# Conv weights issued at the W1 signs, conv strips added last, and W1 summed in other parts

**Profile.** How to read it: one execution, slowest core, us unless ns; L and a number is a source line. 1 busy time by engine, 2 the same in 40 slices (tenths; PEclk the granted TensorE clock), 3 DMA queues, 4 the chain that set the end, 5 groups by cost and what they waited for, 6 DMA issues and landing times.

```text
span 152.4 us, 1951 instructions; the slowest of 8 cores (147.8 to 152.4 us)
## 1 busy us (share of the span) xinstructions
PE 134.3 (88%) x716; PEld 68.6 (45%) x716; DVE 105.0 (69%) x208; ACT 85.1 (56%) x142; POOL 43.6 (29%) x35
## 2 busy tenths in 40 slices
PE   1009899899999994999999999999999999999990
PEld 1006599344444531244444554444444444444690
DVE  0379896997799975798999739677888759310110
ACT  3004786389977999866914968776777700000000
POOL 3005999999980000000000000000000000897000
PEclk9999999999999999599999999999999999999999
DMA  4899999999999734000000000000000000005611
GB/s 105 248 311 303 341 322 352 331 318 318 329 347 333 262 110 176 0 0 0 4 0 0 0 0 0 6 0 0 0 0 0 0 4 0 0 1 220 261 43 30
DMA packets 5387, 19.35 MB, mean 127 GB/s; under 512 B 609, under 2 KB 865, under 8 KB 4482
## 3 DMA queue, kind: packets, MB, share of 16 engines
q1 hardware_dynamic: 5378, 19.22, 38.4%
HBM read 17.12 MB, written 2.10 MB: 126 GB/s over the span
## 4 chain that ended last, share of the span: by engine, by line
PE 66%; DVE 15%; DMA 9%; ACT 7%; issue 1%; SPq 0%
PE ph L720 21%; PE po L746 14%; PE ph L733 10%; PE po L733 10%; DMA w_raw<-conv_w 5%; DMA consts_xs<-memory_rows 4%; PE ps L691 3%; DVE w_q L495 3%; PE po L819 3%; DVE bn L420 3%; DVE h_parts L507 3%; ACT w_q L317 2%; ACT h_parts L356 2%; ACT h L360 2%; DVE x L454 2%; PE ps L819 2%
## 5 line engine op out<-in xcount | busy, mean ns | idle before, releaser
L720 PE MATMUL ph<-xt_hi,w_q 128*128 128x512 f16 x128 | 48.5, 379 | 0.7 <-DVE w_q L495 0.7
L720 PE MATMUL ph<-xt_lo,w_q 128*128 128x512 f16 x128 | 48.5, 379 | 0.0
L283 POOL TENSOR_SCALAR w_q<-w_raw 128x512 f16<-128x512 f32 x16 | 32.2, 2041 | 10.8 <-DMA w_raw<-w 10.8
L289 POOL TENSOR_TENSOR x<-x,b_all 128x512 f32<-128x512 f32 x8 | 9.8, 1268 | 84.8 <-DVE b_all L657 84.8
L507 DVE TENSOR_TENSOR h_parts<-h,h_parts 128x512 f16<-128x512 f32 x32 | 22.7, 716 | 10.5 <-ACT h L360 10.5
L356 ACT ACTIVATE h_parts<-ph,b_s 128x512 f16<-128x512 f32 x32 | 22.6, 705 | 11.7 <-PE ph L720 11.7
L360 ACT ACTIVATE h<-ph,b_s 128x512 f32<-128x512 f32 x32 | 22.6, 705 | 0.0
L746 PE MATMUL po<-w_q,h_parts 128*128 128x512 f16 x96 | 21.1, 379 | 0.0
L691 PE MATMUL ps<-ident 128*128 128x256 f16 x72 | 12.3, 326 | 9.2 <-DVE x L454 9.2
L720 PEld LDWEIGHTS ph<-xt_hi,w_q 128*128 128x128 f16 x128 | 12.6, 98 | 15.8 <-issue 1.1
L720 PEld LDWEIGHTS ph<-xt_lo,w_q 128*128 128x128 f16 x128 | 12.5, 98 | 14.6
(11 more groups left out here) (75 smaller groups left out, 128.2 us busy)
## 6 DMA issues: line engine op xcount, KB each, us to landing
w_raw<-w SPq DMA_DIRECT2D x8, 512.0 KB, 14.1
w_raw<-conv_w SPq DMA_DIRECT2D x4, 1024.0 KB, 11.7
w_raw<-w SPq DMA_DIRECT2D x3, 1024.0 KB, 19.4
x<-x_rows SPq DMA_DIRECT2D x4, 512.0 KB, 15.7
out_rows<-x SPq DMA_DIRECT2D x7, 256.0 KB, 2.1
consts_xs<-memory_rows SPq DMA_DIRECT2D x3, 512.0 KB, 19.8
w_raw<-w SPq DMA_DIRECT2D x4, 256.0 KB, 15.9
consts_xs<-memory_first_rows SPq DMA_DIRECT2D x1, 528.0 KB, 4.8
```

Source lines behind the costliest of these rows:

```text
L283: nc.gpsimd.tensor_scalar(w1_q[:, c, :], w1_raw[:, c, :], 0.0, SIGN_SIZE, ALU.is_ge, ALU.subtract).then_inc(w1_signs_made, 1)
L720: last = nc.tensor.matmul(z_bank(g, c)[:, :], w1_q[:, c, k * P:(k + 1) * P], part[:, k, :], start=(k == 0 and part is xt_hi), stop=(k == C ...
```

**Starting point.**

| what | before |
|---|---|
| median of 3 runs | 153.34 us (152.38 to 153.44) |
| the profiled execution, its time | 154.21 us |
| its span, core 0, the slowest | 152.4 us, granted clock 0.989 |
| core 6 | 151.9 us, granted clock 0.996 |
| core 1 | 148.4 us, granted clock 1.000 |
| busy on core 0: TensorE, VectorE, ScalarE, GpSimd | 134.3, 105.0, 85.1, 43.6 us |
| TensorE waits for conv weights: core 0, core 6, core 1 | 2.2, 1.6, none |

**Task.**

```python
xn = layernorm(x)                        # (4, 2048, 512)
# memory = [conv half | short half], 1024 rows each
compression = conv1d(short[:, :77], conv_w, stride=4) + conv_b
new_short = concat([short[:, 77:], ctx])
new_conv  = concat([low[:, 19:], compression])
x = x + concat([new_conv, new_short])    # built from xn, ctx is not normalised
Wq = clip(round(W / (mean(|W|) + 1e-5)), -1, 1)       # for W1 and W2
h = relu(layernorm(x) @ Wq1.T + b1)      # 512 -> 2048
x = x + h @ Wq2.T + b2                   # 2048 -> 512
```

**Change tried.** The four loads of conv weights wait for the signs of the W1 tiles (the first also for the total of |W1|) instead of for the quantised tiles. The conv input rows are normalised two layer-1 tiles earlier and transposed after tile 11 instead of 13. VectorE adds the four strips of the convolution's result only ahead of the last row tile of group 1. ScalarE moves group 0's rows among its W2 tiles. W1 arrives in 9 parts, one of four tiles; VectorE sums parts 5, 6 and 7 (tiles 12 to 14); there are 18 fillers instead of 30; the first W1 tile is quantised in three cuts. The first memory load is 32 columns wider.

```diff
-W1_PARTS = (2, 2, 2, 2, 2, 2, 1, 1, 1, 1)
+W1_PARTS = (2, 2, 2, 2, 4, 1, 1, 1, 1)
-DVE_PARTS = ((6, 8), (3, 4))
+DVE_PARTS = ((5, 6, 7), (3, 4))
-W1_SUM_WARM = (0, 0, 0, 8, 8, 6, 3, 3, 2, 0)
+W1_SUM_WARM = (0, 0, 0, 10, 0, 5, 3, 0, 0)
+W1_FIRST_CUTS = ((0, 1), (1, 2), (2, CD))
+CONV_TURN_AT = 11
+W2_SIDES_AFTER = (13, 15)
-C_ALL = 32
+C_ALL = 64
...
             for k in range(CD):
-                sp.wait_ge(w1_quant, (k + 1) * RATE)
+                if k == 0:
+                    sp.wait_ge(total_ready, 1)
+                sp.wait_ge(w1_signs_made, (k + 1) * RATE)
                 sp.dma_start(conv_wt[:, k * RATE:(k + 1) * RATE, :].rearrange("p r d -> p (r d)"), conv_w[k]).then_inc(
                     conv_w_loaded[k], DMA)
...
-                if c == 7:
+                if c == 4:
                     root(0, CONV, CONV + 1, 2 * T + 1)
-                if c == CF - 3:
+                if c == CONV_TURN_AT + 1:
                     act.wait_ge(conv_turned, 1)
...
-                if c >= CF - 2:
-                    side_w2(c - (CF - 2))
+                if c in W2_SIDES_AFTER:
+                    side_w2(W2_SIDES_AFTER.index(c))
...
-                if c == 7:
+                if c == 5:
                     root(0, T, 2 * T, 3 * T + 1)
-                if c == 12:
+                if c == 13:
                     root(1, T, 2 * T, 4 * T + 1)
-            for t in range(T):
-                move(0, t)
+                if 6 <= c < 6 + T:
+                    move(0, c - 6)
...
-            quantise_w1(0, slice(0, DH)).then_inc(w1_half_quant, 1)
-            quantise_w1(0, slice(DH, D)).then_inc(w1_quant, 1)
+            for first, end in W1_FIRST_CUTS:
+                quantise_w1(0, slice(first * P, end * P)).then_inc(w1_first_quant, 1)
...
-            after(link(add_memory(1, T - 1)))
+            added = link(add_memory(1, T - 1))
             for t in range(T):
+                if t == T - 1:
+                    more_w2(1)
+                    sum_conv()
+                    after(added)
...
             for c in range(CF):
                 layer1(0, c)
-                if c == 11:
+                if c == CONV_TURN_AT:
                     w2_total()
-                if c == CF - 3:
-                    pe.wait_ge(conv_norm, 1)
...
+                    turn_conv()
+            conv()
```

More of the change, by code:

```diff
@@ L51 @@
 WARM_TURN = 3
-W1_SUM_ORDER = (0, 1, 2, 3, 4, 5, 6, 7, 8, 9)
-W1_SUM_WARM = (0, 0, 0, 8, 8, 6, 3, 3, 2, 0)
+W1_SUM_WARM = (0, 0, 0, 10, 0, 5, 3, 0, 0)
+W1_FIRST_CUTS = ((0, 1), (1, 2), (2, CD))
+CONV_TURN_AT = 11
+W2_SIDES_AFTER = (13, 15)
 TILE_ORDER = (2, 3, 0, 1)
@@ L180, in xattn_ffn_program @@
         w2_sides_made = sem("w2_sides_made")
-        w1_half_quant = sem("w1_half_quant")
+        w1_first_quant = sem("w1_first_quant")
         w1_quant = sem("w1_quant")
@@ L388, in _ @@
                                          ACT.Copy).then_inc(conv_t_ready, 1)
-                if c >= CF - 2:
-                    side_w2(c - (CF - 2))
-            for c in range(2, CF):
+                if c in W2_SIDES_AFTER:
+                    side_w2(W2_SIDES_AFTER.index(c))
+            for c in range(len(W2_SIDES_AFTER), CF):
                 side_w2(c)
-                if c == 7:
+                if c == 5:
                     root(0, T, 2 * T, 3 * T + 1)
-                if c == 12:
+                if c == 13:
                     root(1, T, 2 * T, 4 * T + 1)
-            for t in range(T):
-                move(0, t)
+                if 6 <= c < 6 + T:
+                    move(0, c - 6)
             for t in range(T):
@@ L529, in _ @@
             memory_scales(0, 1)
+            link(nc.vector.tensor_scalar(b1_over[:, :], b1, -B1_CAP, 0.0, ALU.add, ALU.max))
+            after(link(nc.vector.tensor_scalar(b1_s[:, :], b1, B1_CAP, -B1_CAP, ALU.min, ALU.max)))
+            nc.vector.tensor_scalar(b1_s[:, :], b1_s[:, :], SCALE, None, ALU.mult).then_inc(b1_capped, 1)
             for t in range(T + 2):
@@ L548, in _ @@
                 abs_sum_w1(j)
-            link(nc.vector.tensor_scalar(b1_over[:, :], b1, -B1_CAP, 0.0, ALU.add, ALU.max))
-            after(link(nc.vector.tensor_scalar(b1_s[:, :], b1, B1_CAP, -B1_CAP, ALU.min, ALU.max)))
-            nc.vector.tensor_scalar(b1_s[:, :], b1_s[:, :], SCALE, None, ALU.mult).then_inc(b1_capped, 1)
             dve.wait_ge(total_ready, 1)
-            quantise_w1(0, slice(0, DH)).then_inc(w1_half_quant, 1)
-            quantise_w1(0, slice(DH, D)).then_inc(w1_quant, 1)
+            for first, end in W1_FIRST_CUTS:
+                quantise_w1(0, slice(first * P, end * P)).then_inc(w1_first_quant, 1)
             for c in range(1, WQ_LEAD):
@@ L569, in _ @@
                     quantise_w1(c + WQ_LEAD).then_inc(w1_quant, 1)
-                if c == 6:
+                if c == 3:
                     dve.wait_ge(windows_loaded, DMA)
                     variance(0, CONV, stats(0, CONV, conv_rows[:, :]))
-                elif c == 8:
+                elif c == 6:
                     inverse_root(0, CONV, CONV + 1, 3)
@@ L588, in _, with sum_conv @@
                     minus_threshold(1)
[L589 to L598, removed]
+            more_w2(len(W2_SIDES_AFTER))
+            def sum_conv():
+                dve.wait_ge(conv_done, 1)
+                dve.wait_ge(conv_bias_loaded, DMA)
+                so_far = conv_bias[COMP_AT:P, :]
+                for r in reversed(range(RATE)):
+                    if r < RATE - 1:
+                        dve.wait_ge(conv_summed, RATE - 1 - r)
+                    nc.vector.tensor_tensor(conv_sum[COMP_AT:P, :], ps[1][r * STRIP:(r + 1) * STRIP, :], so_far,
+                                            ALU.add).then_inc(conv_summed, 1)
+                    so_far = conv_sum[COMP_AT:P, :]
             for j in range(HALVES):
@@ L614, in _ @@
                 more_w2(1)
-            after(link(add_memory(1, T - 1)))
[L617 to L620, removed]
-            for t in range(T):
+            added = link(add_memory(1, T - 1))
+            for t in range(T):
+                if t == T - 1:
+                    more_w2(1)
+                    sum_conv()
+                    after(added)
+                    dve.wait_ge(conv_summed, RATE)
+                    comp_rows = x1[COMP_AT:P, 1, T - 1, :]
+                    nc.vector.scalar_tensor_tensor(comp_rows, conv_sum[COMP_AT:P, :],
+                                                   consts[COMP_AT:P, C_COMP:C_COMP + 1], comp_rows, ALU.mult,
+                                                   ALU.add).then_inc(x1_made, 1)
                 dve.wait_ge(x1_made, T + t + 1)
@@ L626, in _ @@
                 last = made
-                more_w2(1)
+                if t < T - 1:
+                    more_w2(1)
             variance(1, 2 * T - 1, last)
@@ L678, in w1_threshold @@
                 last = nc.tensor.matmul(po[0][:, 0:1], thr_units[:, :], wsum[:, 0, j:j + 1], start=False,
-                                        stop=(j == W1_SUM_ORDER[-1]))
-                if j == W1_SUM_ORDER[-1]:
+                                        stop=(j == len(W1_PARTS) - 1))
+                if j == len(W1_PARTS) - 1:
                     last.then_inc(total_ready, 1)
@@ L709, in layer1 @@
                     pe.wait_ge(xt_ready, (g + 1) * T)
-                    if g == 0:
-                        pe.wait_ge(w1_half_quant, 1)
                 elif g == 0:
-                    pe.wait_ge(w1_quant, c + 1)
+                    pe.wait_ge(w1_quant, c)
                 for k in range(CD):
-                    if n == 0 and k == CD // 2:
-                        pe.wait_ge(w1_quant, 1)
+                    if n == 0:
+                        for piece, (first, _) in enumerate(W1_FIRST_CUTS):
+                            if first == k:
+                                pe.wait_ge(w1_first_quant, piece + 1)
                     for part in (xt_hi, xt_lo):
@@ L728, in layer2_first @@
                 if c == 0:
-                    pe.wait_ge(h32_ready, CF)
+                    pe.wait_ge(h32_ready, CF - MM1_BANKS + MM2_BANKS)
                 for t in TILE_ORDER:
@@ L762, in _, with turn_conv, conv @@
                 warm_up(WARM_TURN)
-            for j, count in zip(W1_SUM_ORDER, W1_SUM_WARM):
+            for j, count in enumerate(W1_SUM_WARM):
                 w1_threshold(j)
                 warm_up(count)
+            def turn_conv():
+                pe.wait_ge(conv_norm, 1)
+                for k in range(CD):
+                    last = nc.tensor.transpose(ps[0][:, k * P:(k + 1) * P], conv_rows[:, k * P:(k + 1) * P], ident[:, :])
+                last.then_inc(conv_turned, 1)
+            def conv():
+                pe.wait_ge(conv_t_ready, 1)
+                for k in range(CD):
+                    pe.wait_ge(conv_w_loaded[k], DMA)
+                    for r in range(RATE):
+                        last = nc.tensor.matmul(ps[1][r * STRIP:(r + 1) * STRIP, :],
```

(9 more changed lines are left out.)

**Outcome.** New time over old: 0.9918, so faster.

The changed kernel takes 152.21 us (median of 20 runs) against 153.30 us; the ratio is 0.9918 with a 95% interval of 0.9890 to 0.9946. It is faster by 0.8%, 1.1 us, where 3.2 us were forecast, and it lies inside "within 1%". Executions over 1.5% above the fastest of their kernel, or with one die over 1% longer at a lower clock, are left out of the ratios and of the counts further down.

The account below looks back on a forecast made before the run. TensorE was taken to bound the kernel. Core 0 gains 1.1 + 3.75 = 4.85 us, core 1 only 1.1; the slowest core lies near 149 us, gain near 3.2 of 153.34. Forecast 150.1 us, range 148.3 to 152.6.

Parts of the forecast that it names:

- the last one: Whole kernel: after core 0 gains 4.85 us and core 1 1.1 us, the slowest core lies near 149 us, gain near 3.2 us.
- the early issue of the conv weights: Between the layers: the last conv-weight load goes out at 45.1 us instead of 53.44, 8.3 us earlier, saving 3.75 us on core 0.
- the wait between the layers: Convolution, core 0: TensorE runs 24 conv matmuls from 55.84 us, stands for about 2.15 us and resumes at 60.77 us.
- should land before TensorE wants it: Convolution, core 0: the conv weights issued 8.3 us earlier arrive before TensorE needs them, part of the 3.75 us saving.
- the drop of 1.6 us behind it: Start of layer 2, core 0: eight matmuls take 3.34 us against 1.73 us at the later pace, a clock drop costing 1.6 us.
- The start: Ahead of layer 1: 18 fillers instead of 30 bring the total near 25.5 us instead of 26.6, with a smaller first cut; 1.1 us.
- the way to a slower result: TensorE idles, clock drops at layer 1's start (1.6 us), conv wait stays, layer 2 waits for W2: 155 us; slower by over 1% 0.05.

**Why the prediction was right about the sign and wrong about the size.**

The forecast was 150.1 us (148.3 to 152.6) with a chance of 0.80 of faster by over 1%. The measured median is 152.21 us against 153.30, 0.8% faster. The step that made the size wrong is the last one: the slowest core was put near 149 us from the delays of one profiled core, and it was 150.3 us in the mean. Point by point:

- **What made it faster: the early issue of the conv weights.** Alone, with nothing else changed, it took 152.53 us, ratio 0.9913, against 0.9918 for the whole change. The mean slowest core fell from 151.7 to 150.5 us with it, in executions on one chip. That the wait between the layers bounds the slow cores, and that this load nearly ends it, was right.
- **A wrong reason with nearly the right size: a load issued 8.3 us earlier "should land before TensorE wants it", worth 3.75 us on core 0.** The issue came 6.3 us earlier there (47.1 instead of 53.4 us) and the weights landed 2.1 us earlier (58.7 instead of 60.7), still 0.25 us too late; over the eight cores they landed 0.6 us earlier in the mean (59.0 to 58.4). Before, the transfers ran dry near 53 us (25 GB/s) and the last load then landed 7.3 us after its issue. Early, the same load stands in line behind 300 to 325 GB/s of earlier ones and takes 11.6 us. With the early issue alone it went out at 46.3 us on the slowest core and landed at the same 58.7 us: here the early issue gave back the hole in the traffic and no more. It sufficed only because TensorE wants the last weights late, 57 to 59 us in the kernel before (the first conv matmul plus 2.8 us). That core 0 still gained about what was forecast, 1.9 us of wait and the drop of 1.6 us behind it, is luck: the landing was not at 53 us but just at the time when it was wanted. On the other cores the removed wait was worth about 0.5 us less than its length, as the wait for W2 tiles behind it grew from 0.7 to 1.2 us.
- **The step that failed: one profiled core taken for the kernel.** The sum took start, wait and clock drop off core 0 of the profiled execution, 152.4 us, and put the slowest core of the changed kernel near 149 us. Core 0 did go to 148.5 us. But it had the longest wait (2.15 us) and the only drop between the layers, and the mean slowest core of the kernel before is 151.5 us, 0.9 less. After the change other cores are the slowest: in the profiled execution core 3 with a drop at the start of layer 1 (150.9 us) and, at full clock, core 6, whose first rows were added at 12.7 us (150.0 us). Over many executions a core of the kernel before spans 149.8 us in the mean and one of the changed kernel 148.8, a gain of 1.0. The slowest of eight goes from 151.5 to 150.3, a gain of 1.2, and 0.9 in the executions of both that ran on one chip. Neither is 3.2. The step's own arithmetic is loose too: from 152.4 to 149 us is 3.4 us, not 3.2, and it is taken off a median of 153.34 us to which the 152.4 us do not belong; that execution took 154.21 us.
- **The start: 1.1 us forecast, 0.8 us found, and hardly in the time.** From the first added rows to layer 1 it is 16.6 us before and 15.8 us after. But the changed kernel with its start put back took 152.45 us, ratio 0.9930, the same within the interval, and a core of it spans 149.3 us in the mean against 148.8. Part of the gain is spent on the slowest core by a drop of the clock at the start of layer 1: 18 fillers instead of 30 leave TensorE still for 0.35 and 0.54 us among one-column matmuls, and layer 1 then lasts 30.9 instead of 28.9 us. This hit 37 of 224 cores, and the slowest core in 20 of 28 executions. With nine fillers put into those gaps no core of 96 dropped, the start was as early, the mean slowest core was 149.7 us instead of 150.3, and the time was 151.36 us beside 152.17 us. The prediction named this drop, at 1.6 us, only as part of the way to a slower result and gave it no term in the sum; with eight cores and one maximum, something that hits one core in six is the usual case.
- **Not in the sum: 0.4 us of layer 1.** TensorE now waits 0.3 to 0.6 us for the sizes of W2, which VectorE adds up after normalising the conv rows.

What the later conv sum, the earlier moves of group 0 and the other order in layer 2 are worth was not tried one by one. With the old start they and the early issue together span 149.3 us a core, against 149.2 us for the early issue alone. That is not because they do nothing: TensorE's wait of 1.0 to 1.2 us for W2 tiles in layer 2 is gone with the four strip additions (2.9 us of VectorE) moved out of its way, but it waits 0.4 to 0.9 us for the rows of group 1 instead, and layer 1 is 0.5 us longer. The stage from layer 2 on took 89.1 instead of 89.5 us, layer 1 29.0 instead of 28.6. Nor is it settled whether the changed code makes the first rows later: they were added at 11.0 to 11.5 us in the mean in six profiled executions with it and at 10.3 and 10.8 us in two without, which could hide up to 0.7 us of gain.

**What to carry to other kernels.**

When a transfer comes last, look at the GB/s of the stretch before it ends: in this kernel only the hole there was won by an earlier issue, and the bytes in line set the rest. When a wait is removed, look at the next one on the same engine: it can take part of the gain, here 0.5 us. With a maximum over cores, count how often each delay hits a core, over executions, instead of adding up the delays of the slowest core of one profile. Where filler matmuls are cut to start sooner, keep those that stand in gaps: here they cost nothing, as TensorE would have waited anyway.

**What was not expected of the hardware.**

A stretch of one-column matmuls with eight fillers and two gaps of 0.35 and 0.54 us came before a granted clock of half for 3.4 us on cores 3 and 7, but not on others with the same timeline: in the profiled execution cores 0, 4, 5 and 6 had the same 0.89 us of idle time ahead of layer 1 as core 3 and kept the full clock, and so did cores 1 and 2 with 1.55 and 1.13 us. The runs do not show what decides it. The time at which the first rows could be added scattered from 9.5 to 13.5 us between cores and executions, which is as large as all that this change moves.
